# Router logits by three-part bfloat16 products, and the graphs' row normalisation on ScalarE

### What does this kernel compute?

```python
def gnn(X, A, Wv, bv, aw, ab, Wk, bk):           # per graph
    Xw = X @ Wv + bv
    sj, si = Xw @ aw[:d, 0], Xw @ aw[d:, 0]
    e = leaky_relu(sj[:, None, :] + si[:, :, None] + ab[0], 0.2)
    alpha = A * exp(e)
    T = alpha / (sum(alpha, -1, keepdims=True) + 1e-12)
    H, Xk = 0, X
    for k in range(3):
        H = H + Xk @ Wk[k] + bk[k]
        Xk = T @ Xk
    return relu(H)

def ffn(x, switch_w, switch_b, expert_w, expert_b):
    xf = x.reshape(N, D)
    probs = softmax(xf @ switch_w.T + switch_b)   # the logits
    routes, route_probs = argmax(probs, -1), max(probs, -1)
    pos = running count of each token within its expert
    keep = pos < capacity                         # int(1.2 * N / E)
    y = expert_w[e] @ buf[e] + expert_b[e]        # tokens gathered by expert
    return where(keep, y of the token, xf) * route_probs

x = x + gnn(layernorm(x), adj, ...)
x = x + ffn(layernorm(x), ...)
```

### What was edited?

The float32 copy `xft` of the turned rows is taken as the sum of three bfloat16 parts. The upper half-word of each float32 is the first part, read in place. GpSimd subtracts it (`xfr`), the upper half-words of the remainder are the second part, and GpSimd subtracts those too (`xf3`, bfloat16). The router weights are split once into three rounded bfloat16 parts that stand side by side, so each of six products has 48 columns; VectorE adds the three parts of each sum, once in four turns. TensorE makes the logits of a graph one turn later than before, behind the first three products of the turn. ScalarE, no longer GpSimd, makes `x0` of all graphs but the first four, as scale and bias with the factor `nr1`, in the place where it made the default rows; those come at the end of its turn.

```diff
+        swp = sb("swp", [P, KT, 3, E], BF16)
+        swr = sb("swr", [P, 2, KT, E])
+        xft = sb("xft", [P, 2, D])
+        xfr = sb("xfr", [P, 2, D])
+        xf3 = sb("xf3", [P, 2, D], BF16)
+        lgs = sb("lgs", [P, G, E])
...
+        def upper(v):
+
+            return v.bitcast(BF16).rearrange("p (d h) -> p d h", h=2)[:, :, 1]
+
+        def log_span(b2, j, m=1):
+
+            o = (b2 * G + j) * 3 * E
+            return ps_log[:, o:o + m * 3 * E]
+
+        SWS = slice(2 * G * 3 * E, 2 * G * 3 * E + E)
...
                         pool.wait_ge(s_ve1, bat(it, g) + 1)
+                        ge(pool, s_x0, it * BODY + g - G)
                         pool.tensor_tensor(r1[:, q, :], ve1[:, q, :], mhalf[:], ALU.pow).then_inc(s_r1, 1)
                         pool.wait_ge(s_r1, bat(it, g) + 1)
-                    ge(pool, s_x0t, it * BODY + g - 1)
-                    alone(pool)
-                    pool.tensor_scalar(x0[:, g % 2, :], xin[:, g % BODY, :], nm1[:, q, g % G:g % G + 1],
-                                       r1[:, q, g % G:g % G + 1], ALU.add, ALU.mult).then_inc(s_x0, 1)
+                        pool.tensor_tensor(nr1[:, q, :], nm1[:, q, :], r1[:, q, :], ALU.mult).then_inc(s_nr1, 1)
+                    if it * BODY + g < G:
+                        ge(pool, s_x0t, g - 1)
+                        alone(pool)
+                        pool.tensor_scalar(x0[:, g % 2, :], xin[:, g % BODY, :], nm1[:, q, g % G:g % G + 1],
+                                           r1[:, q, g % G:g % G + 1], ALU.add, ALU.mult).then_inc(s_x0, 1)
...
+                if it * BODY + k == 2:
+                    switch_parts()
+                if valid(it, k - LAG_XFT):
+                    last_part(it, k - LAG_XFT)
...
+            def switch_parts():
+
+                pool.wait_ge(s_swc, 1)
+                pool.tensor_copy(swp[:, :, 0, :], swc[:]).then_inc(s_swp, 1)
+                pool.wait_ge(s_swp, 1)
+                pool.tensor_tensor(swr[:, 0], swc[:], swp[:, :, 0, :], ALU.subtract).then_inc(s_swp, 1)
+                pool.wait_ge(s_swp, 2)
+                pool.tensor_copy(swp[:, :, 1, :], swr[:, 0]).then_inc(s_swp, 1)
+                pool.wait_ge(s_swp, 3)
+                pool.tensor_tensor(swp[:, :, 2, :], swr[:, 0], swp[:, :, 1, :], ALU.subtract).then_inc(s_swp, 1)
+
+            def last_part(it, g):
+
+                pool.wait_ge(s_xfe, it * BODY + g + 1)
+                pool.tensor_tensor(xfr[:, g % 2, :], xft[:, g % 2, :], upper(xft[:, g % 2, :]), ALU.subtract).then_inc(s_xfr, 1)
+                pool.wait_ge(s_xfr, it * BODY + g + 1)
+                pool.tensor_tensor(xf3[:, g % 2, :], xfr[:, g % 2, :], upper(xfr[:, g % 2, :]), ALU.subtract).then_inc(s_xf3, 1)
...
+            last_part(IT, BODY - 2)
             for g in range(OUT_LEFT - IT * BODY, G30):
                 row_scatter(IT, g)
+            last_part(IT, BODY - 1)
             tokens(IT, G30)
...
-                go = k - LAG_OUT
-                if valid(it, go):
-                    default_rows(it, go)
+                gn = k + LEAD_X0
+                if valid(it, gn) and it * BODY + gn >= G:
+                    normalised(it, gn)
...
+                go = k - LAG_OUT
+                if valid(it, go):
+                    default_rows(it, go)
+
+            def normalised(it, g):
+                q = g // G % 2
+                j = slice(g % G, g % G + 1)
+                if g % G == 0:
+                    act.wait_ge(s_nr1, bat(it, g))
+                if it * BODY + g == G:
+                    act.wait_ge(s_x0, G)
+                act.wait_ge(s_x0t, it * BODY + g - 1)
+                act.activation(x0[:, g % 2, :], xin[:, g % BODY, :], ACT.Identity, bias=nr1[:, q, j],
+                               scale=r1[:, q, j]).then_inc(s_x0, 1)
+
             def scaled_mask(it, g):
                 c = g % 2
                 act.wait_ge(s_ri, it * BODY + g + 1)
@@ -703,7 +767,8 @@
 
             def turned_rows(it, g):
                 act.wait_ge(s_xft, it * BODY + g + 1)
-                act.copy(xft[:], ps_xt[:, D:2 * D]).then_inc(s_xfe, 1)
+                ge(act, s_log, it * BODY + g - 1)
+                act.copy(xft[:, g % 2, :], ps_xt[:, D:2 * D]).then_inc(s_xfe, 1)
...
-                dve.wait_ge(s_log, b + 1)
+                dve.wait_ge(s_log, (b + 1) * G)
+                dve.tensor_reduce(lgs[:], log_span(g // G % 2, 0, G).rearrange("p (g c e) -> p g e c", c=3, e=E),
+                                  AX_X, ALU.add).then_inc(s_lgs, 1)
                 dve.wait_ge(s_r2, b + 1)
-                dve.tensor_tensor(lg[:], per_expert(ps_log[:, g // G % 2 * G * E:(g // G % 2 + 1) * G * E]),
-                                  over_experts(rows[:, r:r + G, RSTD]), ALU.mult).then_inc(s_lgr, 1)
+                dve.wait_ge(s_lgs, b + 1)
+                dve.tensor_tensor(lg[:], lgs[:], over_experts(rows[:, r:r + G, RSTD]), ALU.mult).then_inc(s_lgr, 1)
...
+                if valid(it, gx - 1):
+                    logits(it, gx - 1)
                 g = k - 1
...
-                if valid(it, gx):
+                if it * BODY + k == B:
                     logits(it, gx)
...
-                pe.wait_ge(s_xfe, it * BODY + g + 1)
+                pe.wait_ge(s_xf3, it * BODY + g + 1)
                 if it * BODY + g == 0:
-                    pe.wait_ge(s_swc, 1)
+                    pe.wait_ge(s_swp, 4)
                 if j == 0:
                     ge(pe, s_lgr, bat(it, g))
-                for t in range(KT):
-                    mm = pe.matmul(ps_log[:, (b2 * G + j) * E:(b2 * G + j + 1) * E], xft[:, t * P:(t + 1) * P],
-                                   swc[:, t, :], start=(t == 0), stop=(t == KT - 1), skip_group_check=True)
-                if j == G - 1:
-                    mm.then_inc(s_log, 1)
+                parts_of = [upper(xft[:, g % 2, :]), upper(xfr[:, g % 2, :]), xf3[:, g % 2, :]]
+                for n, part in enumerate(parts_of):
+                    for t in range(KT):
+                        mm = pe.matmul(log_span(b2, j), part[:, t * P:(t + 1) * P],
+                                       swp[:, t].rearrange("p c e -> p (c e)"), start=(n == 0 and t == 0),
+                                       stop=(n == 2 and t == KT - 1), skip_group_check=True)
+                mm.then_inc(s_log, 1)
```

More of the change, by code:

```diff
@@ L136, in graph_then_experts @@
         r1 = sb("r1", [P, 2, G])
+        nr1 = sb("nr1", [P, 2, G])
         mhalf = sb("mhalf", [P, G])
@@ L156, in graph_then_experts @@
         swc = sb("swc", [P, KT, E])
-        xft = sb("xft", [P, D])
+        swp = sb("swp", [P, KT, 3, E], BF16)
[4 more added lines that the diff above has]
+        lgs = sb("lgs", [P, G, E])
         lg = sb("lg", [P, G, E])
@@ L241, in graph_then_experts @@
         s_r1 = sem("s_r1")
+        s_nr1 = sem("s_nr1")
         s_x0 = sem("s_x0")
@@ L270, in graph_then_experts @@
         s_xfe = sem("s_xfe")
+        s_xfr = sem("s_xfr")
+        s_xf3 = sem("s_xf3")
+        s_swp = sem("s_swp")
+        s_lgs = sem("s_lgs")
         s_log = sem("s_log")
@@ L1025, in centred @@
                 dve.scalar_tensor_tensor(
-                    swc[:], ps_log[:, 2 * G * E:2 * G * E + E].rearrange("p (o e) -> p o e", o=1)
+                    swc[:], ps_log[:, SWS].rearrange("p (o e) -> p o e", o=1)
                     .to_broadcast([P, KT, E]), -1.0 / D, sw[:], ALU.mult, ALU.add).then_inc(s_swc, 1)
@@ L1451, in slot_fn @@
                     for t in range(KT):
-                        mm = pe.matmul(ps_log[:, 2 * G * E:2 * G * E + E], onesf[:], sw[:, t, :],
+                        mm = pe.matmul(ps_log[:, SWS], onesf[:], sw[:, t, :],
                                        start=(t == 0), stop=(t == KT - 1))
```

### Where does the old version spend its time?

How to read it: one execution, slowest core, us unless ns; L and a number is a source line. 1 busy time by engine, 2 the same in 40 slices (tenths; PEclk the granted TensorE clock), 3 DMA queues, 4 the chain that set the end, 5 groups by cost and what they waited for, 6 DMA issues and landing times.

```text
span 718.5 us, 17931 instructions
## 1 busy us (share of the span) xinstructions
PE 692.2 (96%) x4714; PEld 613.9 (85%) x4714; DVE 624.6 (87%) x3001; ACT 523.4 (73%) x1637; POOL 457.9 (64%) x542
## 2 busy tenths in 40 slices
PE   7999999999999999999999999999999999987992
PEld 7888888889999999989999989989898999976881
DVE  6899999988988988898988988898998988888882
ACT  3667777777777777777777777777777777766770
POOL 6446666656667666666667666666667666567775
PEclk9999999999999999999999999999999999998997
DMA  9976666434345454444345444343344433245550
GB/s 273 225 176 156 175 166 172 149 118 143 115 137 163 150 161 147 138 151 131 119 147 164 148 153 154 124 151 124 110 151 151 149 106 105 89 129 170 169 149 1
DMA packets 95458, 104.33 MB, mean 145 GB/s; under 512 B 10729, under 2 KB 85622, under 8 KB 95360
## 3 DMA queue, kind: packets, MB, share of 16 engines
q1 hardware_dynamic: 77104, 65.97, 30.9%
q0 software_dynamic: 15376, 34.30, 15.0%
q10 hardware_dynamic: 2880, 2.92, 1.4%
HBM read 54.13 MB, written 54.76 MB: 152 GB/s over the span
## 4 chain that ended last, share of the span: by engine, by line
PE 84%; DVE 6%; ACT 3%; DMA 2%; issue 2%; POOL 1%; SPq 1%; POOLq 0%; DVEq 0%; ACTq 0%
PE ps_z12a L1363 11%; PE ps_z12b L1363 11%; PE ps_lgb L1363 10%; PE ps_z0a L1363 7%; PE ps_z0b L1363 7%; PE ps_lga L1478 6%; PE ps_z0b L1446 4%; PE ps_z0a L1446 4%; PE ps_z12b L1425 4%; PE ps_xt L1465 3%; PE ps_z12a L1425 3%; PE ps_xt L1393 3%; PE ps_lgb L1509 3%; PE ps_t L1414 2%; PE ps_t L1439 2%
## 5 line engine op out<-in xcount | busy, mean ns | idle before, releaser
L587 POOL DMA_INDIRECT out<-lent,tok x143 | 145.8, 1019 | 124.4 <-DVE lent L1277 104.8
L574 POOL DMA_INDIRECT rowbuf<-rows,idx x128 | 130.4, 1019 | 52.4 <-issue 27.2
L519 POOL TENSOR_SCALAR x<-xin,nm,r 128x256 f32<-128x256 f32 x128 | 85.5, 669 | 14.9 <-PE ps_xt L1393 9.2
L733 ACT ACTIVATE x<-rin 128x255 f32<-128x255 f32 x143 | 86.8, 608 | 6.3 <-DMA rin<-rowbuf 6.2
L1478 PEld LDWEIGHTS ps_lga<-swc,xft 128*128 128x128 f32 x512 | 76.4, 190 | 10.8
L654 ACT CAST xth<-ps_xt 128x256 fp32r<-128x256 f32 x128 | 47.2, 369 | 50.2 <-PE ps_xt L1393 50.2
L714 ACT ACTIVATE od<-rows,oc,oa 128x256 f32<-128x256 f32 x128 | 77.2, 603 | 0.1
L875 DVE TENSOR_TENSOR xtl<-ps_xt,xth 128x256 fp32r<-128x256 f32 x128 | 54.3, 424 | 21.2 <-ACT xft L706 19.2
L702 ACT ACTIVATE tm<-al,ri 128x128 f32<-128x128 f32 x128 | 51.5, 402 | 24.4 <-DVE ri L970 21.0
L515 POOL TENSOR_TENSOR r<-ve,mhalf 128x4 f32<-128x4 f32 x31 | 32.2, 1040 | 52.8 <-ACT ve L689 52.8
L1478 PE MATMUL ps_lga<-swc,xft 128*128 128x16 f32 x512 | 65.6, 241 | 0.0
(11 more groups left out here) (223 smaller groups left out, 2340.2 us busy)
## 6 DMA issues: line engine op xcount, KB each, us to landing
rin<-rowbuf SPq DMA_DIRECT2D x143, 130.0 KB
out<-od SPq DMA_DIRECT2D x32, 512.0 KB, 5.5
xin<-in_x SPq DMA_DIRECT2D x31, 512.0 KB, 4.2
ain<-in_adj SPq DMA_DIRECT2D x32, 256.0 KB, 5.0
ewr<-in_ewT SPq DMA_DIRECT2D x16, 256.0 KB, 3.3
ewr<-negs POOLq DMA_DIRECT2D x16, 256.0 KB, 4.9
out<-lent,tok POOLq DMA_INDIRECT x143, 2.9
rowbuf<-rin ACTq DMA_DIRECT2D x1, 2080.0 KB, 18.7
```

Of the source, the lines that this page charges most:

```text
L519: pool.tensor_scalar(x0[:, g % 2, :], xin[:, g % BODY, :], nm1[:, q, g % G:g % G + 1], r1[:, q, g % G:g % G + 1], ALU.add, ALU.mult).then_ ...
L574: pool.indirect_dma_start(out=rowbuf, out_offset=bass.IndirectOffsetOnAxis(ap=idx[:, i:i + 1], axis=0), in_=rows[:, r, :], in_offset=None, ...
L587: pool.indirect_dma_start(out=out.rearrange("g n d -> (g n) d"), out_offset=bass.IndirectOffsetOnAxis(ap=tok[:, i % RY:i % RY + 1], axis=0 ...
L733: act.activation(x0[:, xr(i), 0:D - 1], rin[:, i % RI, 0:D - 1], ACT.Identity, bias=rin[:, i % RI, NMR:NMR + 1], scale=rin[:, i % RI, RSTD ...
```

### How long did it take before?

| | |
|---|---|
| time, median of 3 runs | 718.91 us (718.89 to 719.24) |
| the profiled execution's own time, and its span | 720.24 us, 718.5 us |
| busy in the span: TensorE, its weight loads | 692.2 us (96%), 613.9 us (85%) |
| busy in the span: VectorE, ScalarE, GpSimd | 624.6 us (87%), 523.4 us (73%), 457.9 us (64%) |
| chain of work that ended last, by engine | TensorE 84%, VectorE 6%, ScalarE 3% |
| the `x0` normalisation of GpSimd between 300 and 600 us | 60 times, so 60 turns |

### Faster or slower?

New time over old: 1.0381, so slower.

The changed kernel takes 746.72 us (median of 8 runs, 745.75 to 748.03) against 719.15 us of the kernel before (8 runs), a ratio of 1.0381 with a 95% interval of 1.0369 to 1.0392: 27.6 us slower. TensorE has not more to do but less, 690.8 us busy against 692.2; it waits. Of the chain of work that ended last, TensorE holds 54% of the span, VectorE 22% and ScalarE 13%, where it was 84, 6 and 3.

What follows compares the result with a forecast made beforehand. The prediction took TensorE to set the pace, at 5.0 us a turn, with the other engines having to keep up. From 719 us, minus 10 for the turns, plus 1.5 at the end, it gave 710 us, 8 times in 10 between 697 and 724.

Steps and rivals of the forecast that it cites:

- minus 10 us for the loop's turns: Loop turns: about half of TensorE's gain is kept, 0.08 us a turn, 10 us.
- TensorE's gain: Logits on TensorE: six bfloat16 products replace float32 ones, saving 0.05 to 0.25 us a turn, likely 0.15 us and 19 us.
- ScalarE: ScalarE's turn: gains a row normalisation of about 0.60 us, reaching 266 us, 4.4 us a turn.
- GpSimd's price: GpSimd's turn: loses 0.67 us, gains two subtractions at 0.75 us each; 4.1 us of work, near 4.8 with gaps and scatters.
- VectorE near 4.5 us a turn: VectorE's turn: one added reduction in four turns leaves it near 4.5 us; a turn much under 4.8 us is unlikely.
- The end: End of the kernel: the last logits wait for both subtractions in a row, plus 1.5 us.
- The rival named: GpSimd: subtractions of 1.0 us or more, over 5.1 us a turn, hold TensorE: 730 us; slower by over 0.2% had 0.25.

### Why was the prediction wrong?

710 us was predicted, with 697 to 724 as the range; 746.72 us was measured, 27.6 us slower than before instead of 9 faster. The main cause is that GpSimd's two new subtractions hold VectorE: with them cut to one column the kernel took 722.62 us. The sum had two terms beside the old time, minus 10 us for the loop's turns and plus 1.5 us for the end. Measured from the first mask (the attention mask `tm`, once a turn) to the last, the turns became 21.2 us longer, and the end 4.7 us.

**TensorE's gain: right.** The prediction gave the bfloat16 logits 0.15 to 0.3 us a turn in place of 0.35, likely 0.15 us less. They take 0.17 to 0.18 us on the chain, and where the chain stays on TensorE the turn fell from 4.88 to 4.69 us. One reason given beside it was wrong: the prediction blamed the float32 logits for the 0.53 us of the two products behind them. With bfloat16 logits at the same place those products still took 0.52 us.

**ScalarE: right in size.** The normalisation takes 0.606 us and ScalarE is busy for 4.2 us a turn (245.86 us, 58 turns) for 4.4 predicted. With the default rows shortened by 0.22 us a turn the kernel took 2.4 us less, so the longer turn of ScalarE is a side cost. Between 300 and 600 us ScalarE holds 41 us of the chain of waits in the changed kernel and none of it once the subtractions are cut, with its own work whole. Its work was not taken away wholly, and its exact share is open.

**GpSimd's price: the step that failed.** The prediction estimated each subtraction at 0.75 us, added GpSimd's work up to near 4.8 us a turn, and asked only whether GpSimd would come late; for what the subtractions do to VectorE it put down nothing. (On the way from 4.1 to 4.8 us it also added scatters that were already in the 194 us it had started from.) The subtractions take 0.62 us, GpSimd is busy for 3.8 us a turn (223.10 us, 58 turns), and it waits for ScalarE.

The steady-state cost falls on VectorE: while GpSimd subtracts, several of VectorE's small instructions that read and write SBUF alone, of 16 or 64 columns, do not finish until about 0.03 to 0.1 us after the subtraction (the scaling and the bias of the logits, with two SBUF inputs, where they were moved beside a subtraction, and in the changed kernel the one-input `full<-left`, 0.43 us for 0.15). Such delayed instructions stand on the chain of waits: the remainder of the woven tile, which TensorE's expert products need, comes behind `full<-left`, in 12 of 14 such turns between 300 and 600 us. With the two subtractions cut to one column the kernel took 722.62 us, 24.1 us less, of the 27.6 us lost, and `full<-left` was off the chain. With GpSimd kept busy as long by memsets, which only write, it took 726.24 us, so 20.5 us belong to what the subtractions do to VectorE. This is the main cause. Of the other 3.6 us, 1.7 lie between the first mask and the last and 1.9 behind the last (88.4 us against 86.5), where GpSimd's time counts. What makes up the 1.7 us is not told apart: the memsets stretched two VectorE instructions themselves (`far<-slot` from 0.16 to 0.53 us, `pr<-rows` from 0.15 to 0.46).

The Trainium skill, "SBUF — State Buffer", section "Who interferes with whom", states that a VectorE instruction with two SBUF inputs contends with a GpSimd instruction that reads SBUF, and not with one that only writes it, and calls the contention an exclusive lock; the pair of runs with subtractions and with memsets agrees, 746.72 against 726.24 us, and so does the two-input `lent_b`, 0.33 us beside a subtraction and 0.22 beside a memset. `full<-left` has only one input; the same section counts instructions of its kind (`tensor_scalar`) among those that can take the shared port too, when their operands meet certain conditions, and its 0.43 us beside a subtraction agrees with that, as do the 0.53 us of `far<-slot`, another `tensor_scalar`, beside a memset.

**VectorE near 4.5 us a turn: the second miss.** Averaged over the 300 us it is 4.65 us, little more. But the average hides one turn in four, in which VectorE's new sum of the three parts (0.36 us) and a wait of 0.43 us for logits now made in that same turn stand ahead of the remainder and of `svs`, both of which TensorE needs. That turn grew from 5.20 to 5.83 us. Without the sum the kernel took 736.58 us, 10.1 us less. With the logits made a turn earlier it took 744.22 us, only 2.5 us less: the scaling then ran into GpSimd's scatter (0.62 us for 0.23) and `lent_b` into a subtraction (0.45 us). With subtractions cut, the same move brought the time from 722.62 to 708.62 us. These costs stand on one another in VectorE's queue and do not add up: which of them shows depends on what GpSimd does at that moment. So the wait for the logits is a real part, hidden until the subtractions are out of the way. With the wait gone and the subtractions cut TensorE was full again and the kernel beat the one before by 10.6 us, though not with exact logits. That this is close to the 9 us forecast is in part luck: the turns gained 14.0 us from the first mask to the last where 10 were forecast, and the start and the end took part of it back. The turns in the first and the fourth place of four are 0.12 and 0.10 us longer than before; with the subtractions cut they stay so (5.17 and 5.20 us), and with the logits moved too the first still takes 5.21 us. What holds that one is open.

**The end: right in kind, too small.** 1.5 us was put down; from the last mask to the end it is 4.7 us more (89.7 against 85.0), and 86.5 with the subtractions cut. There the chain runs through GpSimd, the subtractions in line with its scatters (start, us on the chain, what):

```profile
655.98 0.64 POOL xfr L596
656.68 0.61 POOL xf L598
657.45 0.99 POOL rowbuf L621
...
659.73 0.64 POOL xfr L596
660.44 0.71 POOL xf L598
661.19 0.32 PE ps_lga L1549 x6
```

TensorE stands meanwhile, and its granted clock falls; busy times and clock by stretch:

```profile
655.00:665.00 10.00, 6.70 (x69) 5.59 (x68) 8.42 (x36) 5.70 (x18) 7.95 (x11) 1.00 0.15 54
665.00:675.00 10.00, 6.13 (x40) 5.71 (x40) 6.02 (x41) 4.10 (x10) 7.36 (x9) 0.74 0.44 145
675.00:685.00 10.00, 7.64 (x37) 6.77 (x37) 8.72 (x32) 6.98 (x17) 7.86 (x8) 0.58 0.63 197
```

A mean of 0.58 is mostly 1.2 GHz, between stretches at the full 2.4; TensorE had been busy for 6.7 and 6.1 us of 10 before it. The kernel before falls there too, with a granted clock of 0.88 and 0.78 between 640 and 660 us. By these means the lower level lasts about 7 us there and about 14 in the changed kernel. The 7 us more at half the clock would cost at most 3.4 us of the 4.7, an estimate from these means; no run takes the clock apart from the rest.

**The rival named: right side, wrong way.** It had subtractions of 1.0 us and a GpSimd over 5.1 us a turn. At 0.62 us they were shorter than even the 0.75 us of the main estimate, GpSimd was busy for 3.8 us a turn, and the kernel was still slower than the rival's 730 us.

### What carries over to other kernels?

Before moving element-wise work to GpSimd because it has idle time, look at what VectorE does at that moment: price the work also as a stop of VectorE, for each VectorE instruction with two inputs in SBUF that falls into it, and put it beside VectorE work that reads PSUM. In the changed kernel `svs`, which reads PSUM, began 107 times inside the second subtraction and never took more than its usual 0.14 to 0.16 us. Look at the fullest turn of a loop and not at the average: an engine at 4.65 of 5 us can have a turn in four in which it sets the end. And when undoing one part brings nothing, look for what stretched in its place before calling the part harmless.

### What did the runs show of the hardware that was not expected?

- A VectorE instruction of 16 columns takes 0.43 us beside a subtraction of GpSimd and 0.15 to 0.16 us without; its end follows the subtraction's by 0.03 us.
- An indirect scatter issued by GpSimd can do the same to a two-input VectorE instruction, by where in the scatter it falls: `lg<-lgs,rows`, begun 0.53 us into one, took 0.62 us instead of 0.23 and ended 0.05 us behind it, while `left<-pos,done` of the kernel before, begun 0.04 us into one, took its usual 0.17 us. It was so before the change: `rows<-hb,xin` took 0.55 us for 0.41 in the 30 turns in which it began 0.56 to 0.68 us into a scatter; TensorE set the pace then, and it cost nothing between 300 and 600 us.
- GpSimd's power of 1.04 us on 4 columns, with two inputs, held nothing up: the two-input `lent_b<-step_u,rise` took 0.21 to 0.22 us in the changed kernel in all 23 turns in which it began inside one.
- A GpSimd memset of 400 columns (0.43 us) left VectorE's 64-column `lent_b` at 0.22 us, but came with `far<-slot` at 0.53 us for 0.16.
- Six bfloat16 products of 48 columns, four of their weight loads from every second half-word of float32 data, took 0.16 to 0.18 us on the chain, and those loads 0.10 us each, like the loads of contiguous bfloat16 data beside them.
- Cut to a single column, GpSimd's subtraction of 0.62 us still took 0.20 us, and ScalarE's instruction of 0.60 us still 0.39 us.
